# Two attentions: preparation spread over the quads, ones loaded first, unread products in the beginnings

### What does this kernel compute?

```python
# first attention (by_tokens in the kernel)
Q = (x @ Wq.T).reshape(H, b, s, dkh); K = ...; V = ...
scores = einsum('hbqd,hbkd->hbqk', Q, K)
out = einsum('hbqk,hbkd->hbqd', softmax(scores), V)
# second attention (rope in the kernel)
q, k, v = split(x @ Wqkv.T + bqkv)
q = _apply_rope(q, cos, sin); k = _apply_rope(k, cos, sin)
attn = softmax(einsum('bhqd,bhkd->bhqk', q, k) / sqrt(HEAD_DIM))
out = einsum('bhqk,bhkd->bhqd', attn, v) @ Wout.T + bout
```

### What was edited?

The four pieces of a batch's preparation stand at key step 0 of its four quads, one in each; before, the tokens' piece stood at step 0 of the first quad, queries and keys at two later steps of it, and the values at step 2 of the third. The stores, GpSimd's splitting and the exchanges move with them. The first attention's statistics of batches 3 to 7 on VectorE (`x_spread`) stand ahead of the first maxima. The second attention's ones are sent ahead of the first stores. TensorE makes 40 products that nothing reads before the first maxima, and two before every pair of maximum products of quads 0 and 1; each has 512 columns of bf16 and writes the bank that the outputs use later.

```diff
--- before.py
+++ after.py
@@ -423,8 +423,7 @@
     LAST = QUADS - 1
     RAW = 2
 
-    Q_AT, K_AT = ((0, 2), (0, 3)) if rope else ((0, 1), (0, 2))
-    beside_of = {(0, 0): "n", Q_AT: "q", K_AT: "k", (2, 2): "v"}
+    beside_of = {(0, 0): "n", (1, 0): "q", (2, 0): "k", (3, 0): "v"}
 
     def items(b):
 
@@ -600,16 +599,16 @@
             if reload is not None:
                 for b in range(B):
                     sp.dma_start(c.o[:, TPB * b:TPB * b + TPB, :], reload[:, TPB * b:TPB * b + TPB, :]).then_inc(fetched[b], 16)
+            if rope:
+                for h in range(HALVES):
+                    at = LANES * h + PRODUCTS
+                    sp.dma_start(k_words[at:at + 1 + PARTS, :, :].rearrange("p s t -> p (s t)"), c.ones[0:32 * (1 + PARTS), :]).then_inc(k_ones, 16)
             store(0, 0)
             store(0, 1)
             load(0, keys=False)
             load(1, keys=False)
             store(1, 0)
             store(1, 1)
-            if rope:
-                for h in range(HALVES):
-                    at = LANES * h + PRODUCTS
-                    sp.dma_start(k_words[at:at + 1 + PARTS, :, :].rearrange("p s t -> p (s t)"), c.ones[0:32 * (1 + PARTS), :]).then_inc(k_ones, 16)
             load(2)
             load(3)
             for i in range(QUADS):
@@ -620,8 +619,8 @@
                     store(b, r - 2)
                 if i + RING < QUADS:
                     load(i + RING)
-                if by_tokens and b < B:
-                    store_part(b, r // PARTS, r % PARTS)
+                if by_tokens and r >= 2 and b < B:
+                    store(b, r - 2)
             for n in range(SLOTS):
                 sp.wait_ge(stored[n], 16 * PARTS * (B // AHEAD))
 
@@ -726,10 +725,10 @@
                     values(i + 1)
                 if rope and r == 0 and b + 1 < B:
                     of_o.factors(pool, b + 1)
-                if by_tokens and r <= 1 and b < B:
-                    operand(b, r)
-                if rope and r in (1, 2) and b < B:
+                if by_tokens and r in (1, 2) and b < B:
                     operand(b, r - 1)
+                if rope and r >= 2 and b < B:
+                    operand(b, r - 2)
                 if r == 2 and b + 1 < B:
                     of_x.factors(pool, b + 1)
                 if r == 3 and b < B:
@@ -748,6 +747,11 @@
 
         @block.tensor
         def _(pe):
+            def keep_busy(n):
+
+                for _ in range(n):
+                    nc.tensor.matmul(out_bank, c.ident_bf, c.ones.bitcast(BF16).unsqueeze(1).to_broadcast([128, 2, 256]), start=True, stop=True)
+
             def turn_tokens(b):
                 pe.wait_ge(of_x.normed, TPB * (b + 1))
                 pe.wait_ge(act_taken, acts.room(("n", b)))
@@ -830,9 +834,11 @@
                 project_values(b)
             if rope:
                 pe.wait_ge(k_ones, 16 * HALVES)
+            keep_busy(40)
             for i in range(2):
                 operands_set(i)
                 for m in range(8):
+                    keep_busy(2)
                     if (i, m) == (1, 4):
                         turn_max(0)
                     max_half(i, m, 0)
@@ -859,11 +865,11 @@
                         turn_max(i + 1)
                     if b < B and (i % TPB, k) == (0, 0):
                         turn_tokens(b)
-                    if b < B and (i % TPB, k) == Q_AT:
+                    if b < B and (i % TPB, k) == (1, 0):
                         queries(b)
-                    if b < B and (i % TPB, k) == K_AT:
+                    if b < B and (i % TPB, k) == (2, 0):
                         keys(b)
-                    if b < B and (i % TPB, k) == (2, 2):
+                    if b < B and (i % TPB, k) == (3, 0):
                         project_values(b)
             pv(LAST, 3)
             if rope:
@@ -945,16 +951,16 @@
                     exps(i, k)
                     if k == 0 and i < LAST:
                         rows(i + 1)
+                    if b < B and (i % TPB, k) == (0, 0):
+                        copy_tokens(b)
+                    if b < B and (i % TPB, k) == (1, 0):
+                        keep(b, 0)
+                    if b < B and (i % TPB, k) == (2, 0):
+                        keep(b, 1)
+                    if b < B and (i % TPB, k) == (3, 0):
+                        keep_values(b)
                     if b + 1 < B and i % TPB == 3:
                         of_x.apply_tile(act, c.n, c.x, TPB * (b + 1) + k)
-                    if b < B and (i % TPB, k) == (0, 0):
-                        copy_tokens(b)
-                    if b < B and (i % TPB, k) == Q_AT:
-                        keep(b, 0)
-                    if b < B and (i % TPB, k) == K_AT:
-                        keep(b, 1)
-                    if b < B and (i % TPB, k) == (2, 2):
-                        keep_values(b)
             if rope:
                 out(LAST)
 
@@ -1055,6 +1061,9 @@
                     exchange(b, 0)
                     exchange(b, 1)
                 operand(b, 0)
+            if by_tokens:
+                for b in range(AHEAD + 1, B):
+                    x_spread(b)
             for i in range(2):
                 for m in range(8):
                     take(i, m)
@@ -1069,15 +1078,15 @@
                         out(i - 1)
                     if k == 1 and i >= 1:
                         normalise(i - 1)
-                    if rope and b - 1 < B and (r, k) == (1, 0):
+                    if rope and b - 1 < B and (r, k) == (1, 2):
                         exchange(b - 1, 0)
-                    if rope and b - 1 < B and (r, k) == (1, 2):
+                    if rope and b - 1 < B and (r, k) == (2, 2):
                         exchange(b - 1, 1)
                     if rope and b < B and (r, k) == (0, 1):
                         o_spread(b)
                     if rope and b < B and (r, k) == (1, 3):
                         add(b)
-                    if b < B and (r, k) == (2, 2):
+                    if rope and b < B and (r, k) == (2, 1):
                         x_spread(b)
             if by_tokens:
                 out(LAST)
```

### What did one profiled run look like?

How to read it: one execution, slowest core, us unless ns; L and a number is a source line. 1 busy time by engine, 2 the same in 40 slices (tenths; PEclk the granted TensorE clock), 3 DMA queues, 4 the chain that set the end, 5 groups by cost and what they waited for, 6 DMA issues and landing times. The chain is left out here.

```text
span 1905.3 us, 25770 instructions
## 1 busy us (share of the span) xinstructions
PE 1495.2 (78%) x8437; PEld 857.5 (45%) x8437; DVE 1205.0 (63%) x2904; ACT 1017.8 (53%) x2033; POOL 720.4 (38%) x1352
## 2 busy tenths in 40 slices
PE   3999999993559875457724982699999999899997
PEld 2333333331337764446623651233333333477776
DVE  3888888974745652156567625588888885245453
ACT  2577777772523332166633221277777776454443
POOL 3544444314434554256342775133333300112120
PEclk8799999995666756766656995599999998799999
DMA  6222222200030001100042223222222220100000
GB/s 151 57 68 68 68 69 69 60 22 1 1 112 1 7 10 33 29 7 2 1 117 75 38 35 77 64 69 67 60 67 59 64 60 13 46 7 7 12 12 12
DMA packets 94111, 85.55 MB, mean 45 GB/s; under 512 B 44380, under 2 KB 74118, under 8 KB 93850
## 3 DMA queue, kind: packets, MB, share of 16 engines
q1 hardware_dynamic: 83026, 75.64, 14.2%
q0 software_dynamic: 7680, 6.06, 2.0%
q10 hardware_dynamic: 3272, 2.20, 0.5%
HBM read 55.56 MB, written 29.36 MB: 45 GB/s over the span
## 5 line engine op out<-in xcount | busy, mean ns | idle before, releaser
L1006 DVE TENSOR_REDUCE arena<-psum 128x2 f32<-128x1024 f32 x512 | 602.3, 1218 | 110.4 <-PE psum L787 104.6
L903 ACT ACTIVATE arena<-psum 128x512 f32<-128x512 f32 x1024 | 531.8, 604 | 118.3 <-PE psum L802 117.9
L787 PE MATMUL psum<-pairs 33*128 33x512 f32 x1024 | 417.2, 481 | 35.4 <-DMA pairs<-arena 23.9
L802 PE MATMUL psum<-pairs 35*128 35x512 f32 x1024 | 394.9, 467 | 45.4 <-ACT arena L903 40.9
L802 PEld LDWEIGHTS psum<-pairs 35*128 35x128 f32 x1024 | 172.2, 191 | 309.1 <-ACT arena L903 177.1
L812 PE MATMUL psum<-arena 128*32 128x512 f32 x2048 | 286.6, 634 | 1.9
L2521 POOL TENSOR_SCALAR arena<-arena 128x4 f32<-128x4 f32 x112 | 29.0, 259 | 475.4 <-DVE arena L2515 471.5
L787 PEld LDWEIGHTS psum<-pairs 33*128 33x128 f32 x1024 | 174.9, 194 | 66.8 <-DVE arena L1006 26.6
L2550 ACT ACTIVATE arena<-arena 128x128 f32<-128x128 f32 x216 | 88.6, 481 | 139.2 <-POOL arena L2527 118.9
L2698 ACT ACTIVATE arena<-psum,arena 128x512 f32<-128x512 f32 x128 | 85.7, 684 | 86.8 <-PE psum L2639 84.0
L2512 DVE BATCH_NORM_STATS2 arena<-arena 128x6 f32<-128x128 f32 x448 | 96.5, 277 | 48.8 <-DMA arena<-ec_result 19.4
(11 more groups left out here) (432 smaller groups left out, 2385.0 us busy)
## 6 DMA issues: line engine op xcount, KB each, us to landing
L_q_parts<-arena SPq DMA_DIRECT2D x32, 256.0 KB, 2.9
L_k_parts<-arena SPq DMA_DIRECT2D x32, 256.0 KB, 2.9
arena<-L_q_parts SPq DMA_DIRECT2D x128, 64.0 KB
pairs<-L_q_parts SPq DMA_DIRECT2D x128, 64.0 KB
arena<-L_k_parts SPq DMA_DIRECT2D x60, 128.0 KB
pairs<-L_k_parts SPq DMA_DIRECT2D x60, 128.0 KB
arena<-in_L_ffn_w SPq DMA_DIRECT2D x1, 2048.0 KB, 10.8
ec_result<-arena SPq DMA_DIRECT2D x1, 2048.0 KB
```

Of the source, the lines that this page charges most:

```text
L787: last = nc.tensor.matmul(maxes.bank(("max", i, m))[:, 512 * n:512 * n + 512], columns(q9, MAX_ROW, i, g, 128 * (first + n), 128), columns ...
L802: nc.tensor.matmul(acts.bank(name), columns(k9, ROWS, i, g, 128 * k, 128), columns(q9, ROWS, i, g, 0, 512), start=True, stop=True).then_in ...
L903: nc.scalar.activation(prob[:, k % 2, g, :], acts.bank(name), ACT.Exp, scale=scale).then_inc(act_taken, 1)
L1006: nc.vector.tensor_reduce(neg_max[:, i % 2, 4 * g + first:4 * g + first + 2], maxes.bank(("max", i, m)).rearrange("p (h t) -> p h t", h=2) ...
```

### How long did it take before?

| what | value |
|---|---|
| time, median of 3 runs | 1915.43 us (1903.87 to 1919.85) |
| profiled execution: its own time, span | 1907.31 us, 1905.3 us |
| granted TensorE clock over the span | 0.837 |
| TensorE matmuls | 1495.2 us busy, 78% |
| VectorE | 1205.0 us busy, 63% |
| ScalarE | 1017.8 us busy, 53% |
| GpSimd | 720.4 us busy, 38% |

### What was predicted before the run?

It took the quads to be bound by TensorE, so only the two beginnings could gain: -15 us (second attention), +2 (uneven quads), -2, in sum -15 us less 2 for imperfect overlap, so 1902 us; range 1886 to 1918 us.

### What happened to the run time?

The kernel now needs 1.1% more time.

The changed kernel takes 1922.31 us, the kernel before 1903.03 us beside it: a ratio of 1.0109 (95% interval 1.0077 to 1.0141), slower by 1.1%. Some runs of the kernel before were in a slower state, and a ratio leaves such runs out, so it need not be the quotient of two medians. The profiled execution took 1932.5 us (span 1930.4 us), 10 us over the median; the granted clock over the span is 0.835 against 0.837, so the mean clock does not show the loss. TensorE is busy for 1546.3 us (80%), 51 us more.

What follows compares the result with a forecast made beforehand.

Steps and rivals of the forecast that it cites:

- two unread products ahead of each pair of maximum products: Before each pair of maxima in both attentions: 0.62 us, about filling what VectorE's reduction leaves free.
- the way to the other side: Maxima at half clock, unread products 0.43 us or more, TensorE pacing 32 reductions: about 1928 us; slower by over 1%: 0.07.
- a piece costs the same wherever it stands: In the quads: a projection takes the same TensorE time in any quad; spreading removes nothing, 2 us allowed for uneven quads.
- full clock from the quads' start: First quads of both attentions: a busy TensorE starts them at full clock, 4 us back in the first, 5 in the second.
- The ones sent first: Second attention's beginning: ones cost nothing, operands land at about 1195 us, 40 unread products fill the wait; gain 10 us.
- The delay in the first attention: Before the first attention's maxima: forty products from 38.4 to about 50.5 us make the maxima start 6 us later.

### Why was the prediction wrong?

It forecast 1902 us, a gain of 0.7% on the 1915 us that it started from; the kernel became slower by 1.09%. Two costs that it had put at nothing or next to nothing, of about 0.5 to 0.65% each, outweighed the one gain that it had right.

- **Main cause, first part: two unread products ahead of each pair of maximum products.** Ahead of the quads VectorE takes 16 row maxima, each from one pair of TensorE's products. The prediction sized the two unread products at 0.62 us and said that they about fill what VectorE's reduction leaves free. In the second attention they ran at half clock, where a pair with them took 2.11 us against the 1.22 us of the reduction: TensorE paced the maxima, which took 33.0 us instead of 20.0. With these products alone taken out, the maxima took 20.0 us again and the ratio fell from 1.0109 to 1.0053. With all unread products out it was 1.0044. The prediction had named this as the way to the other side, in both attentions, and judged it unlikely; it came in the second alone.
- **Main cause, second part: the pieces' new places** (a batch's tokens, queries, keys and values, now one at the start of each quad), alone 1.005 (1.0007 to 1.0093), in a trace that also lost the clock once more, for 27 us. The step that failed was that a piece costs the same wherever it stands, so that spreading the pieces changes nothing. Its TensorE time is the same; what it does beside that isn't. By the profiled executions without unread products, against before, quads 0 to 2 took 3.0 and 3.9 us more, and the second attention's quads 3 to 29 took 7.0 us more.
  - The clock. The scores and the maxima use 33 to 35 rows of the array, and ahead of the first projection TensorE stayed at half clock while busy for 20.00 of 20 us. Of the sixteen beginnings of an attention's quads that were traced, in fifteen the rise came within 1 us of the end of work with 128 x 128 weights and 512 columns; in the other, 4.7 us behind it. Such work did not always bring it: two projections at half clock were passed over, and so were 32 unread products, two at a time between the maxima, in 33 us without a gap. Before, that work was the queries' projection in quad 0, 8 and 12 us into the quads; moved to quad 1, the rise came 23 and 27 us in, and quads 0 to 2 took 42.3 and 46.0 us instead of 39.3 and 42.1. Putting unread full-array products, five in a row, into quad 0 near where the projections had stood brought the rise to 75.6 us from 87.7 and to 10 us into the second attention's quads, and gave 40.6 and 42.6 us.
  - VectorE. In the second attention its statistics had lain beside the pieces or just ahead of them, where TensorE's key steps were long anyway. With the pieces gone to key step 0 they made VectorE late, a later step took 3.40 us, and quads 3 to 29 took 341.9 instead of 334.7 us. Moving the statistics to key step 0 too brought the step to 2.66 us and the quads to 334.9 us.
- **A TensorE kept busy did not hold full clock in the quads.** The prediction counted 4 and 5 us as gained by full clock from the quads' start. In the second attention the clock had fallen before the maxima (0.50 from 1210 us on). In the first attention the unread products did give full clock ahead of the quads, where VectorE paced the work and 20.0 us of maxima became only 18.6; it then fell 2.4 us into the quads (0.84 from 68 to 69 us), to 0.50 until 106 us, and quads 0 to 2 took 48.1 instead of 39.3 us. TensorE was busy for 37.00 of the 37 us from 69 us on. The Trainium skill, in "TensorE: Matmul & The Clock Gate", Part 1, says that a monitor sets the clock by how busy TensorE has been recently. By that rule the clock should have come back within the 37 us of work before 106 us; it did not until a projection, and here the measurement decides.
- **The ones sent first** were right: the prediction gave them 10 us. The wait ahead of the maxima shrank from 36.0 to 27.3 us, and to 25.5 us without unread products. The delay in the first attention was 3.2 us, not 6: the 40 products ran at full clock in 0.22 us each, where the prediction had taken 0.31 us from products at half clock.

The shares do not add up closely: pieces alone 1.005, unread products alone 1.0063, less some 10 us for the ones, would make 1.006. That the unread products cost about as much alone as in the change is chance: with the ones late they let the second attention's maxima run at full clock (18.7 us), and cost 10 us there by the 40 standing ahead of them; with the ones early, 5.60 us without work lie between the 40 and the maxima, the clock falls in them, and the maxima take 13 us more. The intervals, 0.3 to 0.5% either way, are too wide to close the sum.

### What carries over to other kernels?

Before moving a small piece of work, ask what else happens because it stands there: which engine catches up under it, and whether it is the work that brings the clock back. In this kernel unread products for the clock paid where TensorE set the pace next, five in a row inside the quads; two at a time between VectorE's maxima they became the new limit, and 40 ahead of a wait lost the clock again in that wait.

### What did the runs show of the hardware that was not expected?

The granted clock did not follow TensorE's busy share. With products of 33 to 35 rows, those with the values on 32 columns and the short ones that turn a batch's tokens, TensorE was busy for 20.00 of 20 us at 1.2 GHz; five products with the full array, 2.31 us of work in one attention and 2.25 in the other, were followed by 2.4 GHz within 1 us. Once there, the same quads held 2.4 GHz for over 300 us in the first attention, with the projections of a batch in every four quads, and for some seven quads behind the last ones.

Work on the full array did not always bring the rise. In the whole change the queries' projection from 85.99 us on was passed over, and the keys', which ended at 106.4 us, brought it; with the unread products alone the one from 73.7 us on was passed over, and the rise came at 81.0 us. And 32 full-array products, two at a time between the maximum products, ran at 1.2 GHz from 1211 to 1244 us with TensorE busy for 33.00 of 33 us; in the first attention the same mix, begun at 2.4 GHz, stayed there. In all three beginnings of quads that full clock reached so, it fell 1.5 to 4.6 us into them. Why it fell there, when the same quads hold it later, stays open.
